# Attention block: two second launches moved, maxima one launch later, a variance read later, and seven key tiles of every unit summed on GpSimd

**Trace summary.** One profiled execution on the slowest core, in us unless ns is written; L12 is line 12 of the kernel. 1 busy time (PEld: TensorE's weight loads), 2 busy tenths in 40 slices (PEclk: granted clock), 3 DMA queues, 4 the chain that ended last, 5 costly groups with the idle time before them and its releaser, 6 DMA issues. The chain is left out here.

```text
span 2326.4 us, 32504 instructions
## 1 busy us (share of the span) xinstructions
PE 2179.3 (94%) x12240; PEld 733.6 (32%) x12240; DVE 1733.4 (75%) x1520; ACT 1534.5 (66%) x2613; POOL 1844.1 (79%) x557
## 2 busy tenths in 40 slices
PE   6788999999999999999999999999999999998987
PEld 3322333333333333323333333333333333232222
DVE  7767777777778777777777777777777777776644
ACT  3356676767667676766767677676767767666662
POOL 2277988979798898979879897987989798787810
PEclk8779999999999999999999999999999999999999
DMA  4101112111121211112111111211111121101101
GB/s 104 32 6 41 46 46 64 31 52 46 28 64 46 61 29 41 50 41 64 46 54 30 42 49 46 64 46 49 34 37 55 46 64 27 47 19 37 55 1 54
DMA packets 65737, 104.64 MB, mean 45 GB/s; under 512 B 23856, under 2 KB 24624, under 8 KB 65584
## 3 DMA queue, kind: packets, MB, share of 16 engines
q1 hardware_dynamic: 65584, 102.57, 15.6%
HBM read 35.14 MB, written 16.78 MB: 22 GB/s over the span
## 5 line engine op out<-in xcount | busy, mean ns | idle before, releaser
L560 ACT ACTIVATE expo<-scores_t 128x512 f32<-128x512 f32 x2048 | 1152.6, 597 | 572.2 <-PE scores_t L787 561.0
L642 DVE TENSOR_REDUCE maxima<-scores_q 128x3 f32<-128x1536 f32 (+1 forms) x688 | 1200.1, 1744 | 370.9 <-PE scores_q L787 368.4
L361 POOL TENSOR_TENSOR exp_sum<-exp_sum,expo 128x2048 f32<-128x2048 f32 x294 | 1332.6, 4533 | 47.1 <-ACT expo L560 12.8
L787 PE MATMUL scores_t<-q_stack,k_stack 97*128 97x512 f16 x2048 | 715.3, 388 | 63.3 <-ACT expo L560 53.2
L787 PE MATMUL pv<-expo,v_tok 128*32 128x512 f32 x4096 | 550.5, 610 | 0.0
L361 POOL TENSOR_TENSOR exp_sum<-expo 128x2048 f32<-128x2048 f32 x62 | 281.4, 4539 | 282.6 <-PE aux_ps L787 247.8
L787 PEld LDWEIGHTS scores_t<-q_stack,k_stack 97*128 97x128 f16 x2048 | 185.1, 96 | 740.5 <-ACT expo L560 563.8
L787 PE MATMUL scores_q<-k_hi,q_hi 32*128 32x512 f16 x2048 | 272.9, 389 | 50.0 <-DVE maxima L642 42.0
L787 PEld LDWEIGHTS scores_q<-k_hi,q_hi 32*128 32x128 f16 x2048 | 71.5, 91 | 400.7 <-issue 342.4
L787 PE MATMUL aux_ps<-pair_sum,mean_ones 128*128 128x256 f32 x512 | 145.0, 390 | 17.3 <-POOL pair_sum L347 16.6
L787 PE MATMUL aux_ps<-hidden,w2t 128*128 128x512 f32 x256 | 132.7, 605 | 4.2 <-ACT hidden L565 4.2
(11 more groups left out here) (93 smaller groups left out, 1855.7 us busy)
## 6 DMA issues: line engine op xcount, KB each, us to landing
x<-in_x_dram SPq DMA_DIRECT2D x16, 1024.0 KB, 4.9
q_stack<-q_hi SPq DMA_DIRECT2D x256, 64.0 KB, 2.0
k_stack<-k_hi SPq DMA_DIRECT2D x256, 64.0 KB, 2.0
y<-in_x_dram SPq DMA_DIRECT2D x16, 1024.0 KB, 4.8
out_dram<-y SPq DMA_DIRECT2D x32, 512.0 KB, 2.8
k_stack<-k_lo SPq DMA_DIRECT2D x128, 64.0 KB, 2.0
q_stack<-q_lo SPq DMA_DIRECT2D x128, 64.0 KB, 2.0
expo<-in_L_conv_W_dram SPq DMA_DIRECT2D x2, 256.0 KB, 3.1
```

The lines of the kernel that those rows point to most:

```text
L361: add(exp_sum[:], first, expo[:, t % RING], ALU.add).then_inc(tiles_added, 1)
L560: nc.scalar.activation(expo[:, s % RING, j, :], scores_t[:, (COL_TILES * s + j) % BANKS_T, :], ACT.Exp, scale=SCALE).then_inc(exp_ready, 1)
L642: nc.vector.tensor_reduce(maxima[:, of[0]:of[-1] + 1], scores_q[:, 0:len(of), :], AX.X, ALU.max).then_inc(max_ready, 1)
L787: return nc.tensor.matmul(dst, lhs, rhs, start=start, stop=stop, skip_group_check=True)
```

**Old kernel.**

- time, median of 3 runs (lowest to highest): 2328.86 us (2328.67 to 2330.73)
- profiled execution, its own time: 2328.34 us
- its span in the trace: 2326.4 us
- granted TensorE clock, mean of the span: 0.981
- TensorE busy: 2179.3 us (94%)
- GpSimd busy: 1844.1 us (79%)
- VectorE busy: 1733.4 us (75%)
- ScalarE busy: 1534.5 us (66%)

**Task.**

```python
res = layernorm(x_tok, norm_w, norm_b)
q = jnp.einsum('bsc,hcd->bshd', res, Q_W) + Q_b
k = jnp.einsum('bsc,hcd->bshd', res, K_W) + K_b
v = jnp.einsum('bsc,hcd->bshd', res, V_W) + V_b
qk = jnp.einsum('bshd,bthd->bhst', q, k) * scale
attn = jax.nn.softmax(qk, axis=-1)
o = jnp.einsum('bhst,bthd->bshd', attn, v)
o = jnp.einsum('bshd,hdc->bsc', o, O_W) + O_b
o = o + x_tok
m = layernorm(o, ln2_w, ln2_b)
m = jax.nn.gelu(m @ W1.T + b1, approximate=False) @ W2.T + b2
out = m + o
```

**Patch.**

- `POOL_TILES` goes from (7, 6, 7, 7) to (7, 7, 7, 7): in unit 1 GpSimd adds a seventh tile, so TensorE's `SUM1` has one tile beside `exp_sum`, not two.
- Among the slots with a second launch 15 is dropped and 8 comes in (in the first image 8 had one already, and 15 is dropped). The second launch of slot 29 goes behind the slot's fourth score tile.
- The launches of an image begin one launch later: slot 29's second launch and not its first is the first of group 1 of the next image. The join of group 0's maxima goes from slot 29 to 30, and `NM0`, which transposes them, goes behind `W2_2` in slot 30.
- ScalarE reads `VAR1_0` and `QK5` behind the slot's fourth exponential instead of the third, and `QK6` behind the third instead of the fourth; both parts of `QK5` are made on VectorE now.
- The pair sum of the second norm's squares of half 1 goes from slot 13 to slot 16 on GpSimd.

```diff
-POOL_TILES = (7, 6, 7, 7)
+POOL_TILES = (7, 7, 7, 7)
...
-    29: ["NM0"], 30: ["W2_2"], 31: ["W2_3"],
+    30: ["W2_2", "NM0"], 31: ["W2_3"],
...
-TWO_LAUNCHES = (0, 2, 5, 7, 13, 15, 18, 21, 24, 27, 29)
-FIRST_TWO_LAUNCHES = (0, 2, 4, 5, 6, 7, 8, 10, 13, 15, 18, 21, 24, 27, 29)
+TWO_LAUNCHES = (0, 2, 5, 7, 8, 13, 18, 21, 24, 27, 29)
+FIRST_TWO_LAUNCHES = (0, 2, 4, 5, 6, 7, 8, 10, 13, 18, 21, 24, 27, 29)
+SECOND_AT_END = {29}
...
-READ_AFTER = {"VAR1_0": 2, "QK5": 2, "QK6": 3}
+READ_AFTER = {"QK6": 2}
...
-             12: [("square", 2, 0)], 13: [("square", 2, 1)]}
+             12: [("square", 2, 0)], 16: [("square", 2, 1)]}
...
-DVE_HI = {3, 4}
-JOINS = {13: 1, 29: 0}
+DVE_HI = {3, 4, 5}
+JOINS = {13: 1, 30: 0}
...
-    AHEAD = LAUNCHES_0 + 3 + len([t for t in TWO_LAUNCHES if t >= 29])
+    AHEAD = LAUNCHES_0 + 2 + len([t for t in TWO_LAUNCHES if t >= 30]) + 1
...
-                    for n, i in launches[1:]:
-                        scores_for_max(n, n % 2, i)
+                    if s not in SECOND_AT_END:
+                        for n, i in launches[1:]:
+                            scores_for_max(n, n % 2, i)
                     if has(b, "attend"):
                         scores_for_exp(b, s, 3)
+                    if s in SECOND_AT_END:
+                        for n, i in launches[1:]:
+                            scores_for_max(n, n % 2, i)
```

More of the change, by code:

```diff
@@ L153, in build @@
     assert SLOTS + len(TWO_LAUNCHES) == LAUNCHES
-    assert [slot_launches(b, s)[0] for b in (0, 1) for s in (13, 29)] == [(1, 0), (1, LAUNCHES_0), (2, 0), (2, LAUNCHES_0)]
+    assert slot_launches(0, 13)[0] == (1, 0) and slot_launches(1, 13)[0] == (2, 0)
+    assert slot_launches(0, 29)[-1] == (1, LAUNCHES_0) and slot_launches(1, 29)[-1] == (2, LAUNCHES_0)
     assert slot_launches(1, 0) == [(1, AHEAD), (1, AHEAD + 1)]
```

**Outcome.** Run time went up by 5.0%.

The changed kernel takes 2443.64 us (2441.82 to 2444.65), against 2328.43 us for the kernel before in the same measurement: ratio 1.0496, 95% interval 1.0482 to 1.0509. It is 115 us slower.

A forecast was written before the change was run, and what follows sets the result against it. TensorE, busy 1838 of 1900 us, was taken as the bound, with GpSimd setting unit 1. Terms 0.1 + 0.3 - 1.2 = -0.8 us an image, about -12 us in fifteen, gave 2317 us, 2303 to 2336 in 8 of 10 cases.

The forecast's parts named there:

- waits outside unit 1: TensorE's waits in the other units, about two thirds of 3.9 us an image; about 1.2 us of them should go.
- GpSimd's chain in unit 1: GpSimd's adds, one more now, end near 1135.7 us and set unit 1; its sum ends near 1137.6, against 1137.50.
- the saved matmuls: One key tile fewer in TensorE's sum of unit 1, about 0.9 us an image, expected to come out as idling.
- The moved launches: Second launch moved from slot 15 to slot 8, into unit 0, which TensorE sets: an estimated 0.3 us more an image.
- The strongest way to the other side: Waits stay or move to slots 7 and 8; GpSimd's chain and extra launch add 0.4 to 0.6 us; slower 0.22.

**Why the prediction was wrong.**

The kernel became 115 us slower (2328.43 to 2443.64), where 12 us of gain were forecast. The main cause is QK5's move to VectorE together with QK6's earlier read on ScalarE (QK5 and QK6 are two of an image's eight Q and K products, both made in slot 24). Put alone into the kernel before, this cost 77 us (2328.99 to 2406.06); with it undone the changed kernel took 2375.22 us, 68 less. The second cause is the seventh key tile on GpSimd in unit 1: with six tiles again the changed kernel took 2398.44 us, 45 less. With both undone it took 2323.69 us, 5 less than before. The two overlap a little. The QK part costs 75 us with six tiles (2398.44 against 2323.69) and 68 with seven; the seventh tile costs 51.5 us with QK5 and QK6 as before (2375.22 against 2323.69) and 45 with them changed. Together they make 120 us, and the rest of the change gives 5 back.

**The step that failed: waits outside unit 1.** The prediction counted QK5's move among the things that take away 1.2 us of TensorE's waits an image. It gave no row for this, and looked neither at what stands ahead of QK5 on VectorE nor at what stands behind the wait on ScalarE. In slot 24 VectorE takes 1.76 us of maxima first, then makes both parts of QK5 (0.74 and 0.75 us). The kernel lets ScalarE read QK6 only once VectorE has released QK5, because both engines raise one counter of finished high parts. And QK6 is now read ahead of the slot's fourth exponential. So ScalarE stood 2.97 us with a score tile ready, and TensorE, with two banks for scores, stood 3.76, where it stood 0.68 before. Unit 2, in which slot 24 lies, grew by 5.35 us an image (36.40 to 41.75), where the waits were to shrink by 1.2. All of it was in the code and in the trace of the kernel before: VectorE's maxima ran from 1031.76 us on while ScalarE, at 1031.92, was already making QK5's high part. The Trainium skill, on the page "TensorE: Matmul & The Clock Gate" (section "Architectural detail: the array is 16× 32×32, not 1× 128×128"), says that ScalarE's and VectorE's queues are strictly first in, first out. The trace agrees, with an exponential whose scores were ready at 1083.8 us starting at 1087.36.

**Which half of it.** With QK6 read behind the fourth exponential, and QK5 still on VectorE, the kernel took 2395.90 us: 48 of the 68 us that undoing both gives. ScalarE still waited 2.33 us, TensorE only 1.79. The earlier read without QK5's move was not run; that it would wait for nothing on VectorE is only read from the code.

**A term that was mis-sized: GpSimd's chain in unit 1.** The prediction saw that GpSimd would set this unit and eat up the saved matmuls, which held. It put the unit's sum only 0.1 us later than before. With QK5 and QK6 as before, unit 1 took 37.23 us with seven tiles and 33.62 us with six: 3.6 us an image, 51.5 us in all. Three things were left out. Adds that follow each other directly lie about 4.7 us apart (1015.90 and 1020.59; three took 13.91), not 4.5; with such gaps GpSimd's chain, from its first add to the end of the last, took 33.30 us (1015.90 to 1049.20), where the prediction's numbers give 32.7. The other parts of the change shorten the unit on TensorE, from 34.72 to 33.62 us, so it has that much more to wait. And the sum behind the idle time ran at half the clock. With that idle time filled, so that the clock stayed up, unit 1 took 35.57 us: of the 3.6 us, 1.7 went with the clock, 0.85 is the excess over the kernel before (34.72), for which the prediction had 0.1, and 1.1 the shorter unit.

**What was not in the prediction at all: the clock.** In slot 24 TensorE's granted clock fell to 0.50 behind the idle time of 3.76 us, and the product with V (`pv`) right behind it took 1.93 or 1.94 us in each of images 2 to 13, instead of 1.07. Ahead of unit 1's sum it depends on the image: behind idle times of 2.37 to 2.67 us the sum took from 1.85 to 3.53 us, 2.63 in the mean, where 1.86 are usual. With QK5 and QK6 as before, behind an idle time as long, the whole sum ran at 0.50 in each of these images and took 3.48 us, so unit 1 grew from 36.39 to 37.23 us. What decides in which images the clock falls is not shown.

This sum is in GpSimd's loop, since GpSimd may add the next unit's tiles only behind it. With 2.3 us of useless matmuls in that idle time, and QK5 and QK6 as before, the clock stayed at 1.00, the sum took 1.86 us, and the kernel went from 2375.22 to 2352.16 us. So 23 of those 51.5 us were the clock's; the rest is read as idle time, less the matmuls saved. In the changed kernel itself the clock's part in this sum is smaller, by an estimate from the two means 0.8 us an image (2.63 - 1.86).

For slot 24 filling was not tried; there the clock's part is an estimate from the traces: with the QK part alone in the kernel before, unit 2 grew by 5.3 us (36.40 to 41.70) and the idle time by 3.1 (0.68 to 3.76), which leaves 2.2 us an image. The Trainium skill, on the same page (section "What's actually happening"), says that a clock gate ahead of the array passes half the pulses when TensorE has been idle and all of them when it has been busy. The trace with QK5 and QK6 as before agrees, with 1.00, 0.50 and 1.00 around the idle time; in the changed kernel the clock stayed at 1.00 through the sum in three of the twelve images.

**The moved launches.** The 0.3 us an image that the launch in slot 8 was to cost unit 0 became 1.26 us, as a wait of 0.77 us for maxima came with it: the second launch of slot 8 waits for the maxima of the slot's first. Dropped in slot 15, such a wait is gone there (0.60 us in the kernel before). Unit 1 lost 1.10 us (34.72 to 33.62) and unit 3 about 0.3, so this rest of the change gains about 0.15 us an image. The waits did move, but their sum hardly fell.

**The strongest way to the other side** was named as about 2337 us, from longer waits and GpSimd's chain. The mechanism of GpSimd was right, and its size was not; the wait in slot 24 was missed.

**What to carry to other kernels.**

Before a small operation is handed to an engine with time to spare, look at what stands ahead of it there in program order, and at what the giver has behind the wait that the hand-over brings: here 0.7 us less on ScalarE, together with the next read moved ahead of an exponential, cost 5.3 us an image. Where an engine that sets the time loses work and another's chain then sets the stage, the saving turns into idle time, and the idle time can cost again as a lower clock. On a loop that passes through TensorE it can pay to keep TensorE working while it waits, even on nothing (2375.22 to 2352.16 us here); better still is to shorten the chain that it waits for (2323.69 us with the seventh tile taken off it).

**What the hardware showed that was not expected.**

How long TensorE stood idle did not alone decide what the clock did. Behind 2.62 to 2.65 us the sum that follows ran at half the clock for 3.48 us, in each of images 2 to 13 of one kernel; in another, behind as long an idle time, the same sum took from 1.85 to 3.53 us. Even behind a wait of 1.79 us the next sum was slowed in four of twelve images (2.65 to 2.68 us instead of 1.86). With 2.3 us of matmuls of no use in the idle time the clock stayed up: 23 us of 2375. GpSimd's adds of 128x2048 float32 into the same buffer, each about 4.55 us, came about 4.7 us apart when one waited for the other, so three of them took 13.91 us.
